# Keys and queries of an attention layer: transposed by feature in fp32, split there, and stacked per head by SBUF DMAs

**Profile.** One profiled execution on the slowest core, in us unless ns is written; L12 is line 12 of the kernel. 1 busy time (PEld: TensorE's weight loads), 2 busy tenths in 40 slices (PEclk: granted clock), 3 DMA queues, 4 the chain that ended last, 5 costly groups with the idle time before them and its releaser, 6 DMA issues.

```text
span 231.8 us, 4486 instructions
## 1 busy us (share of the span) xinstructions
PE 177.8 (77%) x1633; PEld 140.0 (60%) x1633; DVE 147.8 (64%) x415; ACT 129.5 (56%) x207; POOL 102.1 (44%) x165
## 2 busy tenths in 40 slices
PE   0017826398899895977957898979999699979994
PEld 0003313297788693755626464968869586969894
DVE  4979699654955557897824699657828254566322
ACT  0878498675742686579858554365453846430120
POOL 5771011795070454146660542474326734370341
PEclk9999999999999999799999799999999999999999
DMA  6791000500005000000000000000010000000001
GB/s 206 206 356 36 0 1 0 181 3 3 0 4 181 0 1 0 3 0 4 3 7 0 0 3 4 3 3 3 0 50 3 0 25 0 25 1 23 25 1 45
DMA packets 5557, 8.17 MB, mean 35 GB/s; under 512 B 1632, under 2 KB 5024, under 8 KB 5152
## 3 DMA queue, kind: packets, MB, share of 16 engines
q1 hardware_dynamic: 4352, 6.83, 9.1%
q10 hardware_dynamic: 1088, 1.05, 1.4%
q0 software_dynamic: 96, 0.01, 0.1%
HBM read 6.74 MB, written 1.05 MB: 34 GB/s over the span
## 4 chain that ended last, share of the span: by engine, by line
PE 48%; DVE 25%; ACT 11%; issue 6%; POOL 6%; DMA 2%; POOLq 0%; DVEq 0%; SPq 0%; ACTq 0%
PE PS L1253 6%; PE PS L1260 6%; PE PS L1192 4%; PE PS L1030 3%; PE PS L1040 3%; PE PS L1090 3%; PE PS L1159 3%; DVE negm L834 3%; PE PS L1156 3%; PE PS L1178 2%; PE PS L1100 2%; PE PS L1080 2%; ACT parts L607 2%; DVE bn L645 2%; DMA x<-in_x 2%
## 5 line engine op out<-in xcount | busy, mean ns | idle before, releaser
L607 ACT ACTIVATE parts<-PS 128x384 f32<-128x384 f32 x64 | 30.1, 492 | 20.2 <-PE PS L1179 18.6
L834 DVE TENSOR_REDUCE negm<-PS 128x2 f32<-128x512 f32 (+1 forms) x48 | 32.0, 686 | 9.6 <-PE PS L1159 8.8
L346 POOL TENSOR_SCALAR_AFFINE_SELECT parts<-parts 128x256 f32<-128x256 f32 x64 | 25.4, 408 | 27.0 <-ACT parts L607 26.9
L454 POOL TENSOR_TENSOR g_l<-cx,g_h 128x256 fp32r<-128x256 f32 x32 | 23.6, 746 | 30.3 <-DVE g_h L926 30.3
L620 ACT ACTIVATE cx<-PS 128x256 f32<-128x256 f32 x32 | 12.3, 384 | 35.4 <-PE PS L1253 24.6
L364 POOL TENSOR_TENSOR rstd<-vare,half_neg 128x2 f32<-128x2 f32 x16 | 11.3, 707 | 43.9 <-DVE vare L641 43.9
L1260 PE MATMUL PS<-W_h,g_h 128*128 128x256 f32 x64 | 21.2, 331 | 3.0 <-ACT cx L620 2.8
L926 DVE CAST g_h<-cx 128x256 fp32r<-128x256 f32 x32 | 10.8, 344 | 16.1 <-ACT cx L620 15.7
L1253 PE MATMUL PS<-wT_h,W_h 128*128 128x256 f32 x64 | 20.6, 322 | 0.0
L1156 PE MATMUL PS<-caus_b,ident_b 128*128 128x256 bf16 (+1 forms) x48 | 15.6, 326 | 6.4 <-DVE negm L834 5.7
L1260 PE MATMUL PS<-W_l,g_h 128*128 128x256 f32 x64 | 18.1, 282 | 0.0
(11 more groups left out here) (193 smaller groups left out, 495.1 us busy)
## 6 DMA issues: line engine op xcount, KB each, us to landing
swT_s<-in_swT SPq DMA_DIRECT2D x1, 2048.0 KB, 8.0
x<-in_W1T SPq DMA_DIRECT2D x1, 1024.0 KB, 4.8
x<-in_W2T SPq DMA_DIRECT2D x1, 1024.0 KB, 4.8
out<-x SPq DMA_DIRECT2D x8, 128.0 KB, 1.7
x<-in_x ACTq DMA_DIRECT2D x2, 256.0 KB, 4.4
x<-in_x SPq DMA_DIRECT2D x2, 256.0 KB, 4.0
cx<-in_ctx SPq DMA_DIRECT2D x2, 256.0 KB, 6.3
cx<-in_ctx ACTq DMA_DIRECT2D x2, 256.0 KB, 6.7
```

Source lines behind the costliest of these rows:

```text
L346: return nc.gpsimd.affine_select(out=ap, in_=ap, pattern=pattern, base=base, channel_multiplier=mul, compare_op=op, fill=fill)
L454: nc.gpsimd.tensor_tensor(g_l[:, m, :], gT[:, n % 2, :], g_h[:, m, :].bitcast(F32), ALU.subtract).then_inc(g_low, 1)
L607: nc.scalar.activation(prob[:, u % NPROB, :], PS[:, 3 + u % 2, 0:S + P], ACT.Exp, scale=ATT_SCALE).then_inc(exp_done, 1)
L834: nc.vector.tensor_reduce(to, PS[:, n % 2, :].rearrange("p (h k) -> p h k", k=keys), AX.X, ALU.max, negate=True).then_inc(max_done, 1)
```

**Starting point.**

| what | value |
|---|---|
| time, median of 3 runs | 237.28 us (235.75 to 237.29) |
| the profiled execution's own time | 233.55 us |
| its span | 231.8 us |
| granted TensorE clock, mean | 0.985 |
| busy: PE, PEld, DVE, ACT, POOL | 77%, 60%, 64%, 56%, 44% |
| chain that ended last, by engine | PE 48%, DVE 25%, ACT 11%, issue 6%, POOL 6%, DMA 2% |

**Task.**

```python
# layer 0: cross attention replaced by an fp8-rounded product, then a routed expert layer
x = x + tanh(g_xattn[0]) * (fp8(layernorm(x)) @ fp8(ctx) + bias)      # bias: one row per batch
x = x + tanh(g_ffn[0]) * experts_then_w3(layernorm(x))                # 2 of 8 experts per batch, 16x16 blocks per head
# layer 1: causal attention, 16 heads of 16 features, keys = values = ctx
q, k, v = heads(layernorm(x)), heads(ctx), heads(ctx)
x = x + tanh(g_xattn[1]) * softmax(causal(q @ k.T / 4)) @ v
# then 4 of 16 blocks of a 1024-wide feed-forward layer per token
x = x + tanh(g_ffn[1]) * (W2 @ (gelu(W1 @ layernorm(x)) * chosen))
```

**Patch.** Context and, later, normalised queries are written with the features of a head apart (`dims_first`: in each half, feature d of all 8 heads side by side), and transposed as fp32 by feature, four 128x128 transposes a batch instead of 32 of bf16. The split into high, middle and low is done on the transposed data, and DMAs within SBUF copy each part to its 16-row places of the stacked tile: six for each batch of keys, six for each batch of queries, and one for the three rows of ones. The order of the heads on the stacked tile changes (`head_in`). ScalarE makes the high and middle parts, VectorE the two subtractions; GpSimd has no part in the split any more. The queries of batches 0 and 1 are transposed in the expert loop, those of 2 and 3 in slot 0. The bias rows are put between the first transposes and products.

```diff
-KEYS_ROUTER = 10
-KEYS_ACT = range(4, 8)
-
+PART_ROWS = ((0, 1, 2), (3, 4), (5,))
+KEY_ROWS = ((0, 3, 5), (1, 4), (2,))
+STACKED = 6 * 16
+QUERY_TRANSPOSES, QUERY_SPLITS = (0, 4), (0, 1, 6, 7)
...
-        parts = sbuf("parts", [P, T * H * KS], BF16)
-        krow = parts[:].rearrange("p (t h r) -> p t h r", t=T, h=H)
-        kpart = krow[:, :, :, 0:KQ].rearrange("p t h (k d) -> p t h k d", k=6)
-        qpart = parts[:, 0:2 * TB * H * KQ].rearrange("p (a t h k d) -> p a t h k d", a=2, t=TB, h=H, k=6)
-        prob = parts[:, 2 * TB * H * KQ:2 * TB * H * KQ + NPROB * 2 * (S + P)].bitcast(F32).rearrange("p (a s) -> p a s", a=NPROB)
-        kst = sbuf("kst", [P, H, B * S], BF16)
...
+        prob = sbuf("prob", [P, NPROB, S + P])
+
+        kT = prob[:].rearrange("p a s -> p (a s)").bitcast(BF16).rearrange("p (b n s) -> p b n s", n=3, b=B)
+        q3T = sbuf("q3T", [P, 3, C * S], BF16)
+        qT = [kT[:, 0], kT[:, 1], kT[:, 2], q3T[:]]
+        kst = sbuf("kst", [P, B, H, S], BF16)
+        cxp = kst[:, B - 1].rearrange("p h s -> p (h s)").bitcast(F32).rearrange("p (t d) -> p t d", t=T)
+        quant_m = kst[:, 0:2].rearrange("p b h s -> p (b h s)").bitcast(F32).rearrange("p (a s) -> p a s", a=2 * B)
+        spare = kst[0:1, 2].rearrange("p h s -> p (h s)").bitcast(F32)
+        bias_s = spare[:, 0:B * D].rearrange("p (b d) -> p b d", b=B)
+        bias_one = spare[:, B * D:B * D + P]
+        ones_b = sbuf("ones_b", [3, S], BF16)
+        rest = sbuf("rest", [P, 2, C * S])
...
+        def key_bank(b):
+            return 2 + b
+
+        def query_bank(b):
+
+            return (0, 1, 6, 7)[b]
+
+        def head_in(slot):
+
+            return HC * (slot % C) + slot // C
+
+        def natural(a):
+
+            return a.rearrange("p (c j d) -> p c j d", c=C, j=HC)
+
+        def dims_first(a):
+
+            return a.rearrange("p (c d j) -> p c j d", c=C, j=HC)
...
+            def stack_rows(to, part, place, landed):
+
+                sp.dma_start(to[HD * place:HD * (place + 1)].rearrange("d (j c) s -> d j (c s)", c=C), part).then_inc(landed, 16)
+
+            sp.wait_ge(ones_b_done, 1)
+            sp.wait_ge(kT_ps, B)
+            sp.dma_start(kst[KQ:KS].rearrange("r b h s -> r (b h) s"), ones_b[:].unsqueeze(1).broadcast_to((3, B * H, S))).then_inc(key_ones, 16)
+            for b in range(B):
+                for n, done in enumerate((kh_done, km_done, kl_done)):
+                    sp.wait_ge(done, b + 1)
+                    for place in KEY_ROWS[n]:
+                        stack_rows(kst[:, b], kT[:, b, n, :], place, keys_stacked[b])
+
+            def stack_queries(b):
+                for n, done in enumerate((qh_done, qm_done, ql_done)):
+                    sp.wait_ge(done, b + 1)
+                    if b == 2:
+                        sp.wait_ge(w3_ps, B)
+                    if b >= 3:
+                        sp.wait_ge(score_ps, H * (b - 2))
+                    for place in PART_ROWS[n]:
+                        stack_rows(qst[b % 3], qT[b][:, n, :], place, queries_stacked[b])
+
             sp.wait_ge(W1_high, 1)
             sp.wait_ge(W1_low, 1)
             sp.dma_start(raw_w, W2T.rearrange("p m n -> p (m n)")).then_inc(in_W2, 16)
+            for b in range(3):
+                stack_queries(b)
...
+                if s == 1:
+                    stack_queries(3)
...
-            key_rest(0)
-            key_rest(1)
-            nc.gpsimd.memset(krow[:, :, :, KQ:KS].rearrange("p t h r -> p (t h) r"), 1.0).then_inc(kl_done, 1)
-            for b in range(B):
-                inverse_std(1, b)
-
             link(where(block_of[:], [[P, M1], [1, P]], 0, -(FF // E1), ALU.is_ge, 0.0))
             where(block_of[:], [[-P, M1], [-1, P]], FF // E1 - 1, FF // E1, ALU.is_ge, 0.0).then_inc(consts_b, 1)
+            nc.gpsimd.memset(ones_b[:], 1.0).then_inc(ones_b_done, 1)
+            for b in range(B):
+                inverse_std(1, b)
...
+            pool.wait_ge(kl_done, B)
...
-            def query_rest(b):
-                q = heads(tiles(xn, b))
-                v = qpart[:, b % 2].rearrange("p t h k d -> p (t h) k d")
-                pool.wait_ge(qh_done, b + 1)
-                nc.gpsimd.tensor_tensor(q, q, v[:, :, 0, :], ALU.subtract).then_inc(qrest_done, 1)
-
-            def query_low(b):
-                v = qpart[:, b % 2].rearrange("p t h k d -> p (t h) k d")
-                pool.wait_ge(qm_done, b + 1)
-                nc.gpsimd.tensor_tensor(v[:, :, 5, :], heads(tiles(xn, b)), v[:, :, 3, :], ALU.subtract).then_inc(qpart_done, 1)
-
-            inverse_std(2, 0)
-            query_rest(0)
-            inverse_std(2, 1)
-            query_low(0)
-            inverse_std(2, 2)
-            query_rest(1)
-            inverse_std(2, 3)
-            query_low(1)
-            query_rest(2)
-            query_low(2)
+            for b in range(B):
+                inverse_std(2, b)
...
+            def key_high(b):
+                act.wait_ge(kT_ps, b + 1)
+                nc.scalar.copy(kT[:, b, 0, :], PS[:, key_bank(b), :]).then_inc(kh_done, 1)
+
+            def key_middle(b):
+                act.wait_ge(krest_done, b + 1)
+                nc.scalar.copy(kT[:, b, 1, :], rest[:, b % 2, :]).then_inc(km_done, 1)
...
-            for n in range(2):
-                for b in range(2 * n, 2 * n + 2):
-                    act.wait_ge(in_ctx[b], 16)
-                nc.scalar.copy(kv[:, half * n:half * (n + 1), 0, :], heads(cx[:])[:, half * n:half * (n + 1)]).then_inc(kh_done, 1)
+            for b in range(B):
+                act.wait_ge(in_ctx[b], 16)
+                for t in range(TB * b, TB * (b + 1)):
+                    last = nc.scalar.copy(dims_first(cxp[:, t, :]), natural(cx[:, t, :]))
+                last.then_inc(cxp_done, 1)
...
-            for n in range(2):
-                nc.scalar.copy(kv[:, half * n:half * (n + 1), 3, :], heads(cx[:])[:, half * n:half * (n + 1)])
             scale(0)
             scale(1)
             qxT_copy(0)
             scale(2)
             scale(3)
             qxT_copy(1)
-            for n in range(2):
-                last = nc.scalar.copy(kv[:, half * n:half * (n + 1), 5, :], heads(cx[:])[:, half * n:half * (n + 1)])
             qxT_copy(2)
-            act.wait_ge(krest_done, 2)
-            nc.scalar.copy(kv[:, :, 1, :], heads(krest))
             ln_apply(x1, 1, 0).then_inc(y_done, 1)
             qxT_copy(3)
             yT_copy(0)
-            ln_apply(x1, 1, 1).then_inc(y_done, 1)
-            yT_copy(1)
-            nc.scalar.copy(kv[:, :, 4, :], heads(krest)).then_inc(km_done, 1)
-            for b in range(2, B):
+            for b in range(1, B):
+                key_high(b - 1)
                 ln_apply(x1, 1, b).then_inc(y_done, 1)
                 yT_copy(b)
+            key_high(B - 1)
+            for b in range(B):
+                key_middle(b)
             act.wait_ge(xatt_ps, B)
             nc.scalar.copy(vaug[:, :, :, 0:HD].rearrange("p t h d -> p (t h) d"), heads(cx[:])).then_inc(vaug_done, 1)
-            key_copy(4)
-            key_copy(5)
+            act.wait_ge(in_W1, 16)
+            nc.scalar.copy(W1_h[:].rearrange("p c n -> p (c n)"), raw_w).then_inc(W1_high, 1)
...
-                ln_apply(x2, 2, b).then_inc(q_done, 1)
+                act.wait_ge(rstd_done[2], b + 1)
+                for t in range(TB * b, TB * (b + 1)):
+                    last = nc.scalar.activation(dims_first(xn[:, t, :]), natural(x2[:, t, :]), ACT.Identity, bias=shift[:, 2, t:t + 1],
+                                                scale=rstd[:, 2, t:t + 1])
+                last.then_inc(q_done, 1)
 
             def query_high(b):
-                act.wait_ge(q_done, b + 1)
-                if b >= 2:
-                    act.wait_ge(qT_ps, 4 * (b - 1))
-                q = heads(tiles(xn, b)).unsqueeze(2)
-                nc.scalar.copy(qpart[:, b % 2].rearrange("p t h k d -> p (t h) k d")[:, :, 0:3, :],
-                               q.broadcast_to((P, TB * H, 3, HD))).then_inc(qh_done, 1)
+                act.wait_ge(qT_ps, b + 1)
+                if b < 3:
+                    act.wait_ge(keys_stacked[b], STACKED)
+                nc.scalar.copy(qT[b][:, 0, :], PS[:, query_bank(b), :]).then_inc(qh_done, 1)
 
             def query_middle(b):
                 act.wait_ge(qrest_done, b + 1)
-                q = heads(tiles(xn, b)).unsqueeze(2)
-                nc.scalar.copy(qpart[:, b % 2].rearrange("p t h k d -> p (t h) k d")[:, :, 3:5, :],
-                               q.broadcast_to((P, TB * H, 2, HD))).then_inc(qm_done, 1)
-
-            def query_copy(b, i):
-                t, half = divmod(i, 2)
-                act.wait_ge(qT_ps, 4 * b + i + 1)
-                if b == 2:
-                    act.wait_ge(w3_ps, B)
-                if b >= 3:
-                    act.wait_ge(score_ps, H * (b - 2))
-                nc.scalar.copy(qst[b % 3][0:KQ, 8 * half:8 * half + 8, P * t:P * (t + 1)],
```

(215 more changed lines are left out.)

75 lines of the change are left out of this document (15 added, 60 removed).

**After the run.** The kernel now needs 2.9% more time.

The change made the kernel slower. Ten runs of it gave a median of 243.6 us (240.8 to 244.2), ten of the kernel before 236.9 us; the ratio is 1.029, with a 95% interval of 1.024 to 1.035. The forecast was 229 us. The profiled execution took 243.54 us, with a span of 241.8 us in place of 231.8, so the two traces differ by 10.0 us.

What follows compares the result with a forecast made beforehand. Up to the slot loop an engine-to-engine chain was taken to bound the kernel, and slot 1 the last queries' preparation. 2.5 + 1.5 + 3 - 1.5 - 2 + 5 = 8.5 us won gave 228.8; predicted 229 us, range 223 to 237.

Steps and rivals of the forecast that it cites:

- Early part: From the first product to the router's sums: 2.5 us won by moving bias rows, 1.5 us by the keys' split.
- the split of the keys: Ahead of the router's sums: middle copy and low subtraction leave the chain, eight half-microsecond pieces come in; net 1.5 us won.
- the first term: Ahead of the first transposes: two of four bias rows stay ahead, two go behind; 2.5 us won.
- Expert loop: Groups of 16 key transposes go, 3 us won; fp32 query transposes of batches 0 and 1 take back 1.5 us.
- even: At the expert loop's end: GpSimd's split part goes, batch 0's low subtraction and a 1.7 us stacking DMA come; no net change.
- Slot 0: Four more passes on VectorE and waits between them: 2 us lost.
- Slot 1: ScalarE's 3.75 us copy of batch 3's queries and the copies between the exponentials go: 5 us won.
- The feared slow way: 48 stacking DMAs run one behind the other, row scores start about 12 us late: 244 us; slower by over 1% 0.11.

Runs made afterwards that it cites:

- all four edits: Changed kernel with GpSimd's two passes moved, query transposes behind `down`, matmuls of no use, and batch 0's row maxima from a resident tile: 229.0 us, ratio 0.971.

**Why the prediction was wrong.**

The prediction was that the kernel would be faster, 229 us after 237, by 8.5 us won between the first product and slot 1. It took 243.6 us, 2.9% longer than the kernel before (ratio 1.029, 1.024 to 1.035).

**The main cause is two new waits of the same size; the sum had the first at nothing and the second not at all.** One is that the row maxima of batch 0 wait until the low part of its queries is split off and stacked. The other is that GpSimd's long passes now fall on short VectorE instructions of the chain and hold them up. With only the first taken away (the maxima fed from a resident tile) the ratio to the kernel before fell from 1.029 to 1.011; with only the second taken away (two passes of GpSimd started later) it fell to 1.011 too; each is some 4 us, and both intervals lie clear of the changed kernel's. No kernel was tried with just these two taken away. Two smaller costs stand beside them, the order of the query transposes in the expert loop and a lower TensorE clock: with either one treated alone the ratio was 1.022 or 1.021, which the noise does not tell from 1.029, and with both of them and GpSimd's passes it was 0.985. With all four edits the kernel took 229.0 us, a ratio of 0.971.

**Early part: half of it came.** The prediction said that with two of the four bias rows moved the chain wins 2.5 us, and the split of the keys, up to the router's sums, 1.5 us more. The first layer norm's GpSimd step starts at 29.79 in place of 33.53 us, 3.7 us earlier, and the router's product at 46.84 in place of 51.20, 4.4 us earlier. But VectorE was still at the keys' low parts until 52.3, and started the router's sums only 2.1 us earlier than before (2.1 to 3.2 us in the traces of the experiments' kernels, which do the same up to there). So the first term was too small, and the split of the keys, forecast as 1.5 us won, lost 1.6.

**GpSimd: the step that was missing.** The prediction took GpSimd out of the split of the queries and keys and did not ask where its other passes would land. The new wait for the keys' low parts put the four passes over x1b exactly on the router's sums: VectorE's instructions of 0.25, 0.19 and 0.18 us took 0.99, 1.18 and 0.62 us, 2.2 us together, which is the whole of the lead. At the end of slot 0 a cast of 0.35 us took 2.91 us, until the W2 pass of GpSimd ended. Meanwhile the maxima over PSUM kept their 0.69 us. All that were held work on SBUF, but not all on SBUF were held: the router's reduction took 0.27 us beside the first pass, and 0.28 in the kernel before. The Trainium skill, "SBUF — State Buffer", section "Who interferes with whom", states that VectorE's second port pair is shared with GpSimd as an exclusive lock, that instructions with two SBUF inputs, beside a GpSimd instruction that reads SBUF, and copies and casts in a two-port mode contend for it, and that a `tensor_reduce` on this chip never does. The trace agrees in each: the held instructions are two `tensor_tensor` with both inputs in SBUF and two casts, the reductions were not held, and with the passes moved the four took 0.18 to 0.19 us.

**Expert loop: the other way.** The prediction took 3 us off for the key transposes and put 1.5 us on for the fp32 transposes of the queries, 1.5 us won. From the same start at 60.36 the loop's last residual came 1.6 us later. The new transposes themselves are short, 0.66 us for the four of a batch. What cost was their place in TensorE's program: it stood before them until ScalarE had normalised the queries, with a `down` behind them that was ready. With them placed behind `down` the last product of the loop started 3.1 us earlier. The other part is the clock: the first four `up` products took 6.25 us at a granted clock of 0.59, after 8.4 us in which TensorE had been busy for 2.06. With the order and the gap both mended, and GpSimd's passes moved, they took 3.97 us, and from the first `up` to the last residual the loop took 20.7 us in place of 24.0 in the kernel before, 3.3 us won: the transposes taken out were worth more than forecast.

**Head of slot 0: "even" was wrong by 4.5 us.** The prediction set the time that GpSimd no longer needs against a low subtraction and a DMA that lands in 1.7 us. From the loop's last residual to the first row maximum it took 10.7 us in place of 6.2. What GpSimd no longer does brought 1.2 us, up to the end of the loop's statistics. Behind them stand 5.7 us that were not there: two VectorE passes of 0.6 us, of which only the second makes batch 0's low part, then the DMA, which took 3.27 us though the copies ahead of it had had their data 3.8 us before, then TensorE's first products, 1.0 us at a low clock. The 1.7 us was the row of a store of the same 128 KB, but of a different shape: the store reads 128 partitions, and the stacking copies write 128 rows of 1 KB into 16 partitions. The very first copy of the queries, which found no other transfer under way, took 3.2 us too, so it was not a queue that held this one up. The copies of the keys, one behind the other, moved 116 to 125 GB/s with the DMA share at 0.9 or more, where the router's weights, one load from memory spread over 128 partitions, had come at 361. The Trainium skill, "SBUF — State Buffer", section "Door 1: The DMA port swizzle", states that a transfer to partitions 0 to 15 reaches 4 of 16 ports, and gives 104 GB/s for one of 1 MiB; here it was somewhat more, and the measurement decides. That the 16 partitions are the cause is argued and not shown: no run changed their number alone.

**Slot 0: the size was right.** Two us lost to VectorE's four more passes were forecast. From the first maximum to the parts of the maxima it took 11.6 us in place of 9.4. The clock has a share in it: with matmuls of no use ahead of the slot and the clock behind them at 0.90 the stretch took 11.2 us, and in a kernel without them, at 0.50, it took 12.4.

**Slot 1: mis-sized.** Five us were forecast from the copies of the last queries that leave ScalarE. From first exponential to first exponential it took 17.7 us in place of 18.7, 1.1 us won. ScalarE was not what held the slot: its 16 exponentials took 12.8 us in place of 12.2, since TensorE ran the first of them at a clock near 0.5, and behind them the outputs are still transposed and divided, so that the tail shrank from 6.5 us only to 4.9. With GpSimd's passes, the order and the clock mended the same stretch ran at a clock of 1.00 and took 15.1 us, 3.6 us won.

**The feared slow way did not come about.** The prediction's way to slower, at 244 us, was that the 48 copies stand one behind the other and the keys' copies delay the queries'. The time came out close, by luck and not by that way: the keys' 24 copies ran at some 118 GB/s, 1.1 us each, all were issued by 66.8 us, and no step of the chain waits for them. The W2 weights landed after 14.8 us in place of 4.8 behind them, without harm, since ScalarE came to them only at 104.55 us.

**What to carry to other kernels.**

Work taken off an engine is worth nothing until it is asked what that engine's other work now falls on: compare the start and end of every long GpSimd pass with the short VectorE instructions of the chain, and look for ones that take several times their usual time. A transpose or a copy put into an in-order loop needs its operands ready at its place, or all that stands behind it waits too. Price a DMA by a row with the same number of destination partitions and of bytes a piece, and look at the granted clock behind each stretch in which TensorE stands idle for it.

**What the runs showed of the hardware that was not expected.**

An instruction of 32 elements a partition can take 2.91 us when GpSimd works on SBUF, and the profile books it as busy time of VectorE, not as a wait. VectorE's busy total was 148.8 us in the changed kernel and 143.8 with the two passes moved, for the same instructions. So 5 us of what looks like work was waiting.

A filled gap does not always hold the clock behind it. With TensorE busy for 4.75 of the 8.4 us ahead of the expert loop, the granted clock was 1.00 there, and then 0.68 in the 5.4 us that followed, in which it was busy throughout. Why it fell there was not settled.

Taking a wait of TensorE away does not bring the clock back either. With the row maxima freed from the stacking DMA, TensorE was busy for 16.25 of 22.5 us behind them, and the clock was 0.50 all through.
